# First batch normalization of both attention layers, chunk by chunk behind the output projection

**Profiler page.** One profiled execution on the slowest core, in us unless ns is written; L12 is line 12 of the kernel. 1 busy time (PEld: TensorE's weight loads), 2 busy tenths in 40 slices (PEclk: granted clock), 3 DMA queues, 4 the chain that ended last, 5 costly groups with the idle time before them and its releaser, 6 DMA issues. The chain is left out here.

```text
span 1810.9 us, 21860 instructions
## 1 busy us (share of the span) xinstructions
PE 1673.2 (92%) x8752; PEld 1164.4 (64%) x8752; DVE 863.0 (48%) x1934; ACT 508.4 (28%) x884; POOL 331.1 (18%) x258
## 2 busy tenths in 40 slices
PE   8999997999999998998996989679999999997897
PEld 6766665745546447778774867468766555545784
DVE  7764677434374365642553254557431012375601
ACT  1220125434324413113461256132111111121320
POOL 0000003504215002323340335013300000222220
PEclk9999998999999998998998899869989999899899
DMA  6667775434003003303000200013022010302200
GB/s 225 227 238 256 298 275 196 172 142 146 1 1 117 1 0 105 134 0 111 1 2 0 94 1 2 0 47 122 1 57 88 1 59 0 88 0 99 93 1 29
DMA packets 44175, 155.35 MB, mean 86 GB/s; under 512 B 5894, under 2 KB 9290, under 8 KB 38716
## 3 DMA queue, kind: packets, MB, share of 16 engines
q1 hardware_dynamic: 42718, 152.44, 24.1%
q10 hardware_dynamic: 1356, 1.51, 0.4%
HBM read 141.87 MB, written 12.07 MB: 85 GB/s over the span
## 5 line engine op out<-in xcount | busy, mean ns | idle before, releaser
L463 PE MATMUL PS<-hot_src,hot_dst 128*125 128x447 bf16 (+5 forms) x1570 | 222.8, 301 | 6.0 <-DVE hot_src L282 6.0
L463 PEld LDWEIGHTS PS<-hot_src,hot_dst 128*125 128x125 bf16 x1570 | 181.6, 138 | 64.9 <-issue 21.4
L64 PE MATMUL PS<-part_w_high,part_x_high 128*128 128x512 f32 (+1 forms) x392 | 149.1, 380 | 4.3 <-DVE all_X L1418 2.3
L64 PE MATMUL PS<-part_w_low,part_x_high 128*128 128x512 f32 (+1 forms) x392 | 147.5, 376 | 0.0
L64 PE MATMUL PS<-part_w_high,part_x_low 128*128 128x512 f32 (+1 forms) x392 | 146.9, 375 | 0.0
L1499 POOL TENSOR_TENSOR part_w_low<-all_W,part_w_high 128x2048 fp32r<-128x2048 f32 x19 | 89.7, 4721 | 298.4 <-ACT part_w_high L1494 298.4
L64 PE MATMUL PS<-all_W,part_h_columns 128*125 128x512 f32 x240 | 105.2, 593 | 1.0 <-POOL part_h_columns L1022 1.0
L64 PE MATMUL PS<-all_W,part_hidden_columns 128*125 128x512 f32 x240 | 105.0, 592 | 0.0
L280 DVE TENSOR_SCALAR hot_dst<-iota,ids 128x625 bf16<-128x625 f16 x157 | 60.0, 382 | 60.5 <-PE PS L463 60.4
L64 PEld LDWEIGHTS PS<-part_w_high,part_x_high 128*128 128x128 f32 x392 | 75.2, 192 | 19.5 <-issue 3.2
L64 PE MATMUL PS<-relation_counts,part_gated 125*128 125x313 f32 x320 | 84.6, 426 | 0.0
(11 more groups left out here) (414 smaller groups left out, 3071.8 us busy)
## 6 DMA issues: line engine op xcount, KB each, us to landing
all_W<-in_basis SPq DMA_DIRECT2D x32, 2048.0 KB, 8.1
all_W<-in_L_gnn_mw SPq DMA_DIRECT2D x6, 2048.0 KB, 11.9
all_W<-in_L_ffn_W_exp SPq DMA_DIRECT2D x8, 1024.0 KB, 7.3
all_W<-in_L_ffn_experts SPq DMA_DIRECT2D x8, 1024.0 KB, 6.7
all_W<-in_lora_fc SPq DMA_DIRECT2D x8, 1024.0 KB, 9.9
mixed_dram<-all_W SPq DMA_DIRECT2D x2, 2048.0 KB, 16.4
all_W<-mixed_dram SPq DMA_DIRECT2D x2, 2048.0 KB, 9.3
late<-in_L_gnn_cw SPq DMA_DIRECT2D x3, 1024.0 KB, 5.2
```

The source lines that it names most:

```text
L64: last = pe.matmul(out, lhsT, rhs, start=(n == 0), stop=(n == len(pairs) - 1))
L463: return pe.matmul(PS[0:P, bank, at:at + end - first], hot_dst[:, slot, m * P:(m + 1) * P], hot_src[:, slot, first:end], start=(c == first ...
```

**Old kernel.**

| what | value |
|---|---|
| median of 3 executions | 1812.97 us (1811.51 to 1813.1) |
| the profiled execution: own time, span | 1812.91 us, 1810.9 us |
| PE busy | 1673.2 us (92%) |
| DVE busy | 863.0 us (48%) |
| ACT busy | 508.4 us (28%) |
| POOL busy | 331.1 us (18%) |
| mean granted clock of TensorE | 0.944 of full |

**Task.**

```python
x = src                                            # (625, 512)
for l in range(2):
    ...                                            # q, k, v, scores, softmax over the edges of a node -> agg
    attn = agg.reshape(n, D) @ Wo[l].T + bo[l]     # 512 x 512
    x = _batchnorm(x + attn, g1[l], beta1[l])      # mean and variance of each feature over the 625 nodes
    ff = relu(x @ W1[l].T + b1[l]) @ W2[l].T + b2[l]   # 512 -> 64 -> 512
    x = _batchnorm(x + ff, g2[l], beta2[l])
```

**Modification.** The two functions that held a whole batch normalization are split into steps for one chunk or one group of chunks. For the first normalization ("bn1") VectorE and ScalarE now do the sums, the statistics, the root, the factors and the scaling of a chunk before they turn to the next one; the factors are computed on one column at a time in place of four. The products of the second normalization ("bn2") are handled in the order of before, except that each chunk's aggregation follows its statistics directly. TensorE waits for the sums of chunk 0 before ff1 writes its banks, and VectorE waits for the scaled odd chunks before it starts on bn2. The number of matmuls and their order are the same.

```diff
--- before.py
+++ after.py
@@ -1830,43 +1830,51 @@
     bv = b.sb("batch_scale", [128, 4, K])
     z = qT[:, :, 0:PADDED]
 
-    def batch_norm_vector(dve, tag, product, bias, gain, shift):
-
-        for c in range(K + 1):
-            if c < K:
-                bank = 2 * (c % 4)
-                dve.wait_ge(S[product], c + 1)
-                dve.scalar_tensor_tensor(halves(z[:, c, :]), PS[:, bank:bank + 2, 0:HALF], bias[:, c:c + 1],
-                                         halves(b.XT[:, c, :]), ALU.add, ALU.add).then_inc(S[tag + "_sums"], 1)
-            if c >= 1:
-                dve.wait_ge(S[tag + "_sums"], c)
-                dve.bn_stats(bs[:, c - 1, 0, :], z[:, c - 1, 0:HALF]).then_inc(S[tag + "_stats"], 1)
-                dve.bn_stats(bs[:, c - 1, 1, :], z[:, c - 1, HALF:NODES]).then_inc(S[tag + "_stats"], 1)
-        dve.wait_ge(S[tag + "_stats"], 2 * K)
-        for c in range(K):
-            dve.bn_aggr(bm[:, c, :], bs[:, c, :, :].rearrange("p h s -> p (h s)")).then_inc(S[tag + "_aggr"], 1)
-        dve.wait_ge(S[tag + "_aggr"], K)
-        dve.tensor_scalar(bv[:, 0, :], bm[:, :, 1], 1e-5, None, ALU.add).then_inc(S[tag + "_var"], 1)
-        dve.wait_ge(S[tag + "_root"], 1)
-        dve.reciprocal(bv[:, 1, :], bv[:, 1, :]).then_inc(S[tag], 1)
-        dve.wait_ge(S[tag], 1)
-        dve.tensor_tensor(bv[:, 2, :], bv[:, 1, :], gain, ALU.mult).then_inc(S[tag], 1)
-        dve.wait_ge(S[tag], 2)
-        dve.tensor_tensor(bv[:, 3, :], bm[:, :, 0], bv[:, 2, :], ALU.mult).then_inc(S[tag], 1)
-        dve.wait_ge(S[tag], 3)
-        dve.tensor_tensor(bv[:, 3, :], shift, bv[:, 3, :], ALU.subtract).then_inc(S[tag], 1)
-        dve.wait_ge(S[tag], 4)
-        for c in range(0, K, 2):
-            dve.tensor_scalar(b.XT[:, c, 0:NODES], z[:, c, 0:NODES], bv[:, 2, c:c + 1], bv[:, 3, c:c + 1], ALU.mult, ALU.add
-                              ).then_inc(S[tag + "_even"], 1)
-
-    def batch_norm_scalar(act, tag):
-        act.wait_ge(S[tag + "_var"], 1)
-        act.activation(bv[:, 1, :], bv[:, 0, :], ACT.Sqrt).then_inc(S[tag + "_root"], 1)
-        act.wait_ge(S[tag], 4)
-        for c in range(1, K, 2):
-            act.activation(b.XT[:, c, 0:NODES], z[:, c, 0:NODES], ACT.Identity, bias=bv[:, 3, c:c + 1],
-                           scale=bv[:, 2, c:c + 1]).then_inc(S[tag + "_odd"], 1)
+    def batch_sums(dve, tag, c, product, bias):
+        bank = 2 * (c % 4)
+        dve.wait_ge(S[product], c + 1)
+        dve.scalar_tensor_tensor(halves(z[:, c, :]), PS[:, bank:bank + 2, 0:HALF], bias[:, c:c + 1],
+                                 halves(b.XT[:, c, :]), ALU.add, ALU.add).then_inc(S[tag + "_sums"], 1)
+
+    def batch_stats(dve, tag, c):
+        dve.wait_ge(S[tag + "_sums"], c + 1)
+        dve.bn_stats(bs[:, c, 0, :], z[:, c, 0:HALF]).then_inc(S[tag + "_stats"], 1)
+        dve.bn_stats(bs[:, c, 1, :], z[:, c, HALF:NODES]).then_inc(S[tag + "_stats"], 1)
+        dve.wait_ge(S[tag + "_stats"], 2 * (c + 1))
+        dve.bn_aggr(bm[:, c, :], bs[:, c, :, :].rearrange("p h s -> p (h s)")).then_inc(S[tag + "_aggr"], 1)
+
+    def batch_scale(dve, tag, group, groups, gain, shift):
+
+        done = 4 * groups
+        c = slice(group[0], group[-1] + 1)
+        dve.wait_ge(S[tag + "_aggr"], group[-1] + 1)
+        dve.tensor_scalar(bv[:, 0, c], bm[:, c, 1], 1e-5, None, ALU.add).then_inc(S[tag + "_var"], 1)
+        dve.wait_ge(S[tag + "_root"], groups + 1)
+        dve.reciprocal(bv[:, 1, c], bv[:, 1, c]).then_inc(S[tag], 1)
+        dve.wait_ge(S[tag], done + 1)
+        dve.tensor_tensor(bv[:, 2, c], bv[:, 1, c], gain[:, c], ALU.mult).then_inc(S[tag], 1)
+        dve.wait_ge(S[tag], done + 2)
+        dve.tensor_tensor(bv[:, 3, c], bm[:, c, 0], bv[:, 2, c], ALU.mult).then_inc(S[tag], 1)
+        dve.wait_ge(S[tag], done + 3)
+        dve.tensor_tensor(bv[:, 3, c], shift[:, c], bv[:, 3, c], ALU.subtract).then_inc(S[tag], 1)
+
+    def batch_apply_vector(dve, tag, c, groups):
+        dve.wait_ge(S[tag], 4 * (groups + 1))
+        dve.tensor_scalar(b.XT[:, c, 0:NODES], z[:, c, 0:NODES], bv[:, 2, c:c + 1], bv[:, 3, c:c + 1], ALU.mult, ALU.add
+                          ).then_inc(S[tag + "_even"], 1)
+
+    def batch_root(act, tag, group, groups):
+        c = slice(group[0], group[-1] + 1)
+        act.wait_ge(S[tag + "_var"], groups + 1)
+        act.activation(bv[:, 1, c], bv[:, 0, c], ACT.Sqrt).then_inc(S[tag + "_root"], 1)
+
+    def batch_apply_scalar(act, tag, c, groups):
+        act.wait_ge(S[tag], 4 * (groups + 1))
+        act.activation(b.XT[:, c, 0:NODES], z[:, c, 0:NODES], ACT.Identity, bias=bv[:, 3, c:c + 1],
+                       scale=bv[:, 2, c:c + 1]).then_inc(S[tag + "_odd"], 1)
+
+
+    CHUNKWISE, AT_ONCE = [[c] for c in range(K)], [list(range(K))]
 
     with nc.Block() as block:
         @block.sync
@@ -1937,8 +1945,21 @@
                 if n >= 2:
                     last_source_tile(n - 2)
 
-            batch_norm_vector(dve, "bn1", "wo", cols["bo"], cols["g1"], cols["beta1"])
-            batch_norm_vector(dve, "bn2", "ff2", cols["b2"], cols["g2"], cols["beta2"])
+            for c in range(K):
+                batch_sums(dve, "bn1", c, "wo", cols["bo"])
+                batch_stats(dve, "bn1", c)
+                batch_scale(dve, "bn1", CHUNKWISE[c], c, cols["g1"], cols["beta1"])
+                if c % 2 == 0:
+                    batch_apply_vector(dve, "bn1", c, c)
+            dve.wait_ge(S["bn1_odd"], K // 2)
+            for c in range(K + 1):
+                if c < K:
+                    batch_sums(dve, "bn2", c, "ff2", cols["b2"])
+                if c >= 1:
+                    batch_stats(dve, "bn2", c - 1)
+            batch_scale(dve, "bn2", AT_ONCE[0], 0, cols["g2"], cols["beta2"])
+            for c in range(0, K, 2):
+                batch_apply_vector(dve, "bn2", c, 0)
             if layer == 1:
 
 
@@ -2009,10 +2030,15 @@
                                        bias=ntop[:, n, e:e + 1], scale=1.0, accum_out=total[:, n, e:e + 1]
                                        ).then_inc(S["probs"], 1)
             attended(TILES - 1)
-            batch_norm_scalar(act, "bn1")
+            for c in range(K):
+                batch_root(act, "bn1", CHUNKWISE[c], c)
+                if c % 2 == 1:
+                    batch_apply_scalar(act, "bn1", c, c)
             act.wait_ge(S["ff1"], 1)
             act.activation(halves(fT), PS[0:64, 0:2, 0:HALF], ACT.Relu, bias=cols["b1"][0:64, :]).then_inc(S["ff"], 1)
-            batch_norm_scalar(act, "bn2")
+            batch_root(act, "bn2", AT_ONCE[0], 0)
+            for c in range(1, K, 2):
+                batch_apply_scalar(act, "bn2", c, 0)
             if layer == 1:
                 for step in range(TILES + 4):
                     if step < TILES:
@@ -2120,6 +2146,7 @@
                                       [(wo[:, k, c * 128:(c + 1) * 128], aT[:, k, h * HALF:(h + 1) * HALF])
                                        for k in range(K)])
                 last.then_inc(S["wo"], 1)
+            pe.wait_ge(S["bn1_sums"], 1)
             for k in range(K):
                 pe.wait_ge(S[("bn1_even", "bn1_odd")[k % 2]], k // 2 + 1)
                 for h in range(2):
```

**Outcome.** Change in run time: -0.62%.

The changed kernel takes 1801.36 us, the median of 5 executions (1798.64 to 1808.21), against 1812.97 us before. The ratio is 0.9938, with a 95% interval of 0.9917 to 0.9960. In a second, longer comparison (12 executions against 30) it was 0.9944 (0.9925 to 0.9962). The profile of the first comparison fell on its longest execution, 1808.21 us.

A forecast was written before the change was run, and what follows sets the result against it. TensorE was taken to bound the stretch as a serial chain; ending ff1 earlier saves 6.1 us in the first layer and 5.6 in the second, 11.7 less, giving 1801.3 us, range 1799.3 to 1805.0.

The forecast's parts named there:

- The vector chain keeps up: First normalization, chunks 0 to 2: each chunk's vector chain, estimated at 3.8 us, fits within the next chunk's 4.28 us product.
- The other way that had been weighed: First normalization: chains over 5 us per chunk, ff1 waits for chunks in turn at half clock, 1817 us; slower: 0.01.
- The last chunk's chain: Before ff1's last four records: statistics end 971.9, then 0.2 + 1.25 + 0.9 to 974.3; records of 1.1 us end ff1 near 975.4.
- The clock in ff1: ff1 behind the projection: 0.27 us per record instead of the lower level's 6.46 us for 16; twelve records take 3.2 us.
- The clock in ff2: ff2 behind its wait: clock expected to hold, as 0.87 us before left records at 0.28 us; a fall costs 2 to 4.
- The rest keeps its length: Second normalization and everything downstream: length unchanged, with no more work on TensorE.

**Why the prediction was right, and which of its steps were off.**

**The main cause.** The kernel got about 11 us faster because ff1, the 512-to-64 product of each layer, no longer waits for the whole batch normalization. Three quarters of it run directly behind the output projection, and it keeps the full clock. From the projection's end to ff1's end 11.31 and 10.82 us passed before in the two layers, and 5.52 us in each now: 11.1 us less. With TensorE held until all four chunks were scaled, and all else as in the change, the program took 1815.86 us, a ratio of 1.0015 (1.0000 to 1.0030) to the kernel before: nothing is left of the gain.

**The vector chain keeps up: right.** It was forecast that each of the first three chunks would be normalized within the 4.28 us of the next chunk's product. The first chunk's vector work ran from 956.11 to 959.96 us, 3.85 us, against an estimate of 3.8, and VectorE then waited 0.35 us for the next product. The other way that had been weighed, chunks that fall behind the products so that ff1 waits for each in turn, didn't come about.

**The last chunk's chain: right in kind, 0.3 us short per layer.** Forecast were 4.1 us from the projection's end to ff1's last four records, and 5.2 us to its end; measured were 4.25 and 5.52 us. So 11.7 us were forecast for the two layers up to ff1's end, and 11.1 came. Half of the miss is the four records themselves, 1.27 us and not 1.1. The rest is in the chain: the last statistics end 970.06 + 0.47 - 968.72 = 1.81 us behind the projection against 1.68, and the variance starts 0.27 us after that (970.80) against 0.2. The sum had taken over rows of the old order, in which the statistics that follow a sum on VectorE are those of the chunk before and don't need it; the kernel before:

```profile
961.83 0.87 DVE L1839 SCALAR_TENSOR_TENSOR part_q_columns<-PS,all_U,all_XT 128x626 f32<-128x626 f32 x1 [3.35 <-PE PS L64]
962.61 0.48 DVE L1843 BATCH_NORM_STATS2 part_batch_stats<-part_q_columns 128x6 f32<-128x313 f32 x1
```

There the statistics start 0.78 us behind the sum's start; done directly behind their own sum they start 969.66 - 968.75 = 0.91 us behind it.

**The clock in ff1: right.** The forecast was that without the long idle time ff1 would get the full clock. Before, behind 4.85 us of idleness, it ran at the lower level, 1.2 GHz, for much of its time (0.50 from 975.00 to 977.00 us); after the change it ran at 1.00 in both layers. With extra products in the old kernel's idle time, and ff1 no earlier, ff1 took 4.44 us instead of 6.46 and 5.96, and the program 1811.04 us (ratio 0.9980, 0.9967 to 0.9993). So of the 11.1 us about 3.5 us are clock (2.0 and 1.5), and some 7.6 us are overlap.

**The clock in ff2, the 64-to-512 product: wrong.** The prediction inferred from one wait of 0.87 us before ff2, which had left it at 4.49 us, that the clock would hold behind the new wait of 0.9 us too. Now there are two such waits close together, 0.94 and 0.87 us, and ff2 took 6.30 and 8.33 us in one execution, 4.49 and 6.63 us in another. With short extra products in both waits it took 4.49 us in both layers, though the program as a whole, 1803.80 us, was no faster for it. The stated range did allow 2 to 4 us for such a fall. The rest of the normalization hid part of it: where ff2 took 6.30 us, 1.8 us more than at full clock, the scaling of the second normalization came only 0.4 us later (10.48 us from ff2's start against 10.07). The Trainium skill (TensorE: Matmul & The Clock Gate, What's actually happening) says that the clock goes between two levels and that the monitor which sets it runs free of the kernel's start, so that the point of a switch shifts from run to run. The traces agree: ff2's clock differed between two executions of the same program.

**"The rest keeps its length": wrong by 0.8 us in the second normalization.** It was taken as unchanged, although the diff moves each aggregation directly behind its statistics. From ff2's start to the scaling 9.67 us passed before, and 10.07 us after, wherever ff2 was at full clock. VectorE's timeline shows it; the kernel before:

```profile
986.37 0.85 DVE L1839 SCALAR_TENSOR_TENSOR part_q_columns<-PS,all_U,all_XT 128x626 f32<-128x626 f32 x1
987.14 0.48 DVE L1843 BATCH_NORM_STATS2 part_batch_stats<-part_q_columns 128x6 f32<-128x313 f32 x1
987.54 0.47 DVE L1844 BATCH_NORM_STATS2 part_batch_stats<-part_q_columns 128x6 f32<-128x312 f32 x1
987.92 0.85 DVE L1839 SCALAR_TENSOR_TENSOR part_q_columns<-PS,all_U,all_XT 128x626 f32<-128x626 f32 x1
```

And the changed kernel in its second profiled execution:

```profile
976.78 0.82 DVE L1836 SCALAR_TENSOR_TENSOR part_q_columns<-PS,all_U,all_XT 128x626 f32<-128x626 f32 x1
977.52 0.48 DVE L1841 BATCH_NORM_STATS2 part_batch_stats<-part_q_columns 128x6 f32<-128x313 f32 x1
977.91 0.47 DVE L1842 BATCH_NORM_STATS2 part_batch_stats<-part_q_columns 128x6 f32<-128x312 f32 x1
978.41 0.21 DVE L1844 BATCH_NORM_AGGREGATE part_batch_mean<-part_batch_stats 128x2 f32<-128x12 f32 x1
978.54 0.82 DVE L1836 SCALAR_TENSOR_TENSOR part_q_columns<-PS,all_U,all_XT 128x626 f32<-128x626 f32 x1
```

A chunk takes 987.92 - 986.37 = 1.55 us there and 978.54 - 976.78 = 1.76 us here: the aggregation waits for the end of the statistics (977.91 + 0.47 = 978.38) before it starts, and the next sum stands behind it. Three such aggregations add 3 x 0.21 us, and at the end one of 0.21 us stands in place of four in a row, 0.42 us: 0.4 us in all. With the four aggregations alone put back at the end the program took 1805.25 us (ratio 0.9963, 0.9951 to 0.9974); that didn't settle their price, as ff2 was at the lower level in both layers of the traced execution and hid it. The Trainium skill (VectorE: DVE Perf Modes, The DRAIN you can't avoid) says that an instruction that reads what the one ahead of it on the same engine wrote isn't safe without a semaphore, unless another stands between; no run here tried it without. So such a wait is moved to where it is already met, not dropped.

**The number: the median is 0.1 us from the forecast, closer than the steps were, and that closeness is luck.** The stretch from the projection's end to the second normalization's scaling saved 7.4 and 9.5 us over both layers in two executions (11.1, less 0.8 in the second normalization, less 2.9 and 0.7 for ff2's clock), where 11.7 were forecast. The medians moved by 11.6 us (5 executions each) and 11.8 us (12 against 30). The means of the longer comparison, 1813.8 us over 30 executions and 1803.6 over 12, lie 10.2 us apart, and its interval spans 7 to 14 us. The 1 to 4 us between stretch and program are of the size of the differences in code that no change touches: the first layer's projection started at 953.09 us before, and at 951.59 and 949.04 us in the two executions after. Between the layers the first of these two lost 2.6 us again (138.74 us from the scaling to the next projection, against 136.10 before), the second nothing (136.20). Whether the median contains a gain outside the stretch is open; that the early start of ff1 carries the gain is shown by the kernel in which TensorE was held, with nothing left of it.

**What to carry to other kernels.**

Where a matmul sums over chunks and each chunk's input comes out of a chain of small steps, look from where the first chunk could be ready, not from where the last one is: only the last chunk's chain (4.25 us here) has to stand on the path, and the products of the others cover most of it. Count the clock on both sides of a wait that is filled: the product behind it got its full speed back, but two remaining waits of 0.9 us in a row cost the product after them up to 3.8 us. When a helper is split for reuse, read what the split does to its other caller: putting each dependent small step directly behind its source cost the second normalization 0.4 us per layer.

**What the hardware showed that was not expected.**

- Two idle times of TensorE of only 0.94 and 0.87 us, with 1.27 us of products between them, were followed in five of six cases by 0.50 of the full clock for part or nearly all of the next product (6.13 to 8.33 us instead of 4.49); filled with short products, they weren't in two of two. In the kernel before, a single wait of 0.87 us behind 6 us of work left the clock at 1.00 in both layers; waits of 0.65 and 0.87 us with 4.44 us of work between were followed by a fall in one case of two (6.43 and 4.49 us). What decides between the cases stays open.
- The mean granted clock goes with the time of an execution: the same changed kernel took 1797.95 us at 0.951 and 1810.88 us at 0.939. In its first profile one stretch within the attention loop is at the lower level. It begins at a product that comes after waits of 1.65 and 1.71 us with 1.32 us of work between them:

```profile
1047.35 2.45 PE L2103 MATMUL PS<-part_k_columns,part_q_columns 64*125 64x313 f32 x8 [1.71 <-DVE part_score_max L1936]
...
1045.90:1052.70 6.80, 5.35 (x20) 3.85 (x22) 3.91 (x13) 2.48 (x7) 3.44 (x4) 0.50 0.00 0
```

  In the kernel before the same product took 1.32 us behind the same waits. The stretch from the first layer's end to the second projection took 138.74 us with the fall, and 136.20 us in the changed kernel's other execution, without it. Of the traces of kernels with an early ff1, three of four have it (138.74, 139.11 and 138.98 us against 136.20), of the three others none (136.10, 135.98 and 136.64 us). So the change may bring on a loss of some 2.5 us that the forecast didn't have; seven traces don't settle whether it does.
- On VectorE an instruction that waits for the one directly ahead starts about 0.03 us after that one's recorded end (978.41 against 978.38), and one that doesn't starts about 0.08 us before it (987.14 against 987.22).
